# Layer 1 of a graph network: each span gathered once into a ring of spans, and the linear layer folded into the next product

## The edit

Layer 1 gathers each span once. Its rows go to slot m mod 32 of a ring of 32 spans (1564 indirect transfers in place of 1760). VectorE no longer knows a step's rows at build time: at the start of each block it loads 16 slot addresses from `slot_row` into registers (8 for the steps whose scores are made, 8 for those that are weighed) and reads the rows at them. GpSimd frees a slot when the last step of its old span has been weighed (`free_row`), and SyncE turns "spans ready" into "rows of this step ready" (`ready_row`, `rows_rdy`). The sum el+er is made step by step in place of once a block, out of two banks that alternate by step.

Between the layers, Wl·Wge is formed once (`folded`), so the tables of layer 1 come straight from h2T; the product with Wl itself moves to the output stage, where TensorE adds h2·Wl, the residual and the negative part of the leaky function in one bank. GpSimd's subtraction there goes; the output stage loads h2T and xm in place of xh, which is one 128 KB tile more.

```diff
+            def gathers_1():
+                for m in range(NSPAN + LAND):
+                    if m < NSPAN:
+                        old = m - SLOTS
+                        if old >= 0:
+                            if old % ST == 0:
+                                free = nc.values_load_multi_w_load_instructions(
+                                    free_row[0:1, old:min(old + ST, NSPAN)], engines=[mybir.EngineType.Pool],
...
+                            pool.wait_ge(E_["ev_made"], free[old % ST])
+                            pool.sem_inc(S_["gather_free"], 1)
+                        for k in range(2):
+                            pool.indirect_dma_start(
+                                out=rows[1][m // ST % RING[1]][:, 2 * (m % ST) + k, :], out_offset=None, in_=ft_tab,
+                                in_offset=bass.IndirectOffsetOnAxis(ap=srcs[:, m, k:k + 1], axis=0),
+                            ).then_inc(gat[m // ST % 2][m % ST], 16)
+                    n = m - LAND
+                    if n >= 0:
+                        pool.wait_ge(gat[n // ST % 2][n % ST], GAT0 + 32 * (n // (2 * ST) + 1))
+                        pool.sem_inc(S_["span_rdy"], 1)
+                pool.sem_inc(S_["span_rdy"], 1)
...
+            for b in range(NB):                                  # SyncE
+                n = nc.values_load_multi_w_load_instructions(
+                    ready_row[:, b * ST:(b + 1) * ST], engines=[mybir.EngineType.SP], min_val=1, max_val=NSPAN + 1,
...
+                for s in range(ST):
+                    sp.wait_ge(S_["span_rdy"], n[s])
+                    sp.sem_inc(S_["rows_rdy"], 1)
...
-                elif s == 0:
-                    wait(pe, E_["smade"], B.c - 1)
+                else:
+                    p, r = step_at(B, s - 2)
+                    wait(pe, E_["sadd"], 9 * p.n + r + 1)
...
-                        m = mm(bank[2 + B.par][:, c * H:(c + 1) * H], a, qs[:, s, 0:H])
+                        m = mm(bank[2 + s % 2][:, k * H:(k + 1) * H], a, qs[:, s, 0:H])
...
-            def el_er(B):
-                dve.wait_ge(gat[1][B.slot][0], 16 * CH * (B.glap + 1))
-                dve.wait_ge(E_["qexp"], B.c * ST + ST)
+            def el_er(B, s, at):
+                dve.wait_ge(S_["rows_rdy"], B.n * ST + s + 1)
+                dve.wait_ge(E_["qexp"], B.c * ST + s + 1)
+                V.tensor_tensor(hc(sred[:, :])[:, :, 2 * s:2 * s + 2], step_rows(at)[:, :, HV:FTW].rearrange("p c h -> p h c"),
+                                bank[2 + s % 2][:, 0:2 * H].rearrange("p (c h) -> p h c", h=H),
                                 ALU.add).then_inc(E_["sadd"], 1)
...
+                    if layer == 1:
+                        now = slots(first) if B.live else None
+                        lo, hi = max(first - 12, 0), min(first - 4, NS)
+                        then = slots(min(lo, NS - ST)) if lo < hi else None
...
-                    pe.wait_ge(S_["m_cp3"], 2 * u + 2)
-                    turned(5, D, hlT, S_["m_tr3"])
+                    pe.wait_ge(S_["m_cp2"], u + 1)
+                    pe.wait_ge(S_["f_w"], 3)
                     wait(pe, S_["m_fo"], 3 * u)
-                    product(bank[7][:, 0:D + 2 * H], hlT, w_ge, S_["m_mm3"])
+                    product(bank[7][:, 0:D + 2 * H], h2T, w_lge, S_["m_mm2"])
...
-                if on(3, t):
-                    pe.wait_ge(S_["m_cp2"], t - 2)
-                    for k in range(2):
-                        for c in range(2):
-                            m = mm(bank[6][:, k * P:(k + 1) * P], w_l[:, c, k * P:(k + 1) * P],
-                                   h2T[:, c * P:(c + 1) * P], c == 0, c == 1)
-                    m.then_inc(S_["m_mm2"], 1)
...
+            for t in range(NT):                                  # TensorE, output stage
+                k = t % FR
+                o = bank[t % 3][:, 0:D]
+                pe.wait_ge(S_[f"f_in{k}"], 48 * (t // FR + 1))
+                wait(pe, S_["f_out"], t - 2)
+                for c in range(2):
+                    mm(o, fin_h[k][:, c * P:(c + 1) * P], w_l[:, c, :], c == 0, False)
+                mm(o, ident[:, :], fin_xm[k], False, False)
+                pe.wait_ge(S_["f_neg"], t + 1)
+                mm(o, neg, fin_n[t % 3], False, True).then_inc(S_["f_lin"], 1)
```

More of the change, by code:

```diff
@@ L48 @@
 RING = (2, 4)
+SLOTS = RING[1] * ST
+LAND = 4
 FR = 6
@@ L229, in build @@
         recf = carve(LC * 8 * P)
+        last_row = carve(LC * P).bitcast(I32)[0:1, :]
+        free_row = tile_of[:, :].bitcast(I32)[0:1, 0:NSPAN]
+        ready_row = tile_of[:, :].bitcast(I32)[32:33, :]
         rec = recf.rearrange("p (c f) -> p c f", c=LC)
@@ L237, in build @@
         w_2 = carve(FC * D).rearrange("p (k n) -> p k n", k=FC)
-        w_l = carve(2 * D).rearrange("p (k n) -> p k n", k=2)
+        w_lge = carve(2 * (D + 2 * H)).rearrange("p (k n) -> p k n", k=2)
+        w_lt, blr, v_lge = carve(4 * P), carve(2 * P), carve(D + 2 * H)
         w_ge = carve(2 * (D + 2 * H)).rearrange("p (k n) -> p k n", k=2)
-        v_bp, v_g1, v_b1n, v_g2, v_b2n, v_b2, v_al, v_ar = [carve(D) for _ in range(8)]
+        v_bp, v_g1, v_b1n, v_g2, v_b2n, v_b2, v_al, v_ar, v_blr = [carve(D) for _ in range(9)]
         v_b1, v_bl = carve(FC), carve(2)
@@ L244, in build @@
         y, y2, h1, h1T, gT = carve(D), carve(D), carve(D), carve(D), carve(FFN)
-        z, z2, xm, h2, h2T, hlT, xh = [carve(D) for _ in range(7)]
+        z, z2, xm, h2, h2T, xmb = [carve(D) for _ in range(6)]
         fo, wtmp = carve(FTW), carve(D)
         used[0] = 0
-        v_gb = carve(D)
-        fin_in, fin_xh = [[carve(w) for _ in range(FR)] for w in (HV, D)]
-        fin_a, fin_b, fin_p, fin_n, fin_c, fin_o, fin_d = [[carve(w) for _ in range(3)] for w in (D, D, D, D, D, D, 2 * H)]
+        w_l = steps[:, 0:2 * D].rearrange("p (k n) -> p k n", k=2)
+        v_gb = steps[:, 2 * D:3 * D]
+        neg = carve(P)
+        fin_h = [carve(D) for _ in range(FR)]
+        fin_in, fin_xm = [[carve(w) for _ in range(FR)] for w in (HV, D)]
+        fin_a, fin_b, fin_p, fin_n, fin_o, fin_d = [[carve(w) for _ in range(3)] for w in (D, D, D, D, D, 2 * H)]
         dloc, lk, bm = [v[:, :, :].rearrange("p (b s) k -> p b (s k)", s=ST) for v in (dlocs, lks, bms)]
@@ L279, in build @@
         acs = [[sem(f"acs{layer}{p}") for p in range(2)] for layer in range(2)]
-        gat = [[[sem(f"gat{p}_{s}") for s in range(ST)] for p in range(2)],
-               [[sem(f"gath{k}")] for k in range(RING[1])]]
+        gat = [[sem(f"gat{p}_{s}") for s in range(ST)] for p in range(2)]
+        GAT0 = 32 * (NB // 2)
         ROW = 4
@@ L428, in _, with gathers_0 @@
                 rstd(0, S_["q_rstd"], 2 * t, S_["q_rstd"])
[L430 to L436, removed]
+            def gathers_0():
+                for b in range(NB):
+                    B = Blk(b, 0)
                     for c in range(CH):
-                        if c % 2 == 0 and B.n >= ring:
-                            pool.wait_ge(E_["ev_made"], (B.c - ring) * ST + c // 2 + 1)
+                        if c % 2 == 0 and b >= RING[0]:
+                            pool.wait_ge(E_["ev_made"], (b - RING[0]) * ST + c // 2 + 1)
                             pool.sem_inc(S_["gather_free"], 1)
@@ L444, in turn @@
                         pool.indirect_dma_start(
[L445 to L450, removed]
+                            out=rows[0][B.slot][:, c, :], out_offset=None, in_=kv_tab,
+                            in_offset=bass.IndirectOffsetOnAxis(ap=srcs[:, b * ST + c // 2, c % 2:c % 2 + 1], axis=0),
+                        ).then_inc(gat[B.slot][c // 2], 16)
+            def gathers_1():
[6 more added lines that the diff above has]
+                                    free_row[0:1, old:min(old + ST, NSPAN)], engines=[mybir.EngineType.Pool],
+                                    min_val=NS + 1, max_val=2 * NS,
+                                    skip_runtime_bounds_check_because="a span's last step is one of the NS steps")[1]
+                            pool.wait_ge(E_["ev_made"], free[old % ST])
[10 more added lines that the diff above has]
+                pool.sem_inc(S_["span_rdy"], 1)
             pool.wait_ge(S_["x_cp"], 16)
@@ L474, in m_turn @@
                     pool.tensor_tensor(hb, ht, v_bp, ALU.add).then_inc(S_["m_hb"], 1)
+                if on(3, t):
+                    pool.wait_ge(S_["m_dve2"], M2 * (t - 3) + 5)
+                    wait(pool, S_["m_sxm"], 16 * (t - 3))
+                    pool.tensor_tensor(xmb, xm, v_blr, ALU.add).then_inc(S_["m_xmb"], 1)
             m_turns(pool, m_turn)
-            pool.wait_ge(S_["m_sxh"], 16 * NT)
+            pool.wait_ge(S_["m_sxm"], 16 * NT)
+            pool.wait_ge(S_["m_sh2"], 16 * NT)
             pool.wait_ge(S_["m_sft"], 16 * NT)
[L479 to L491, removed]
+            pool.wait_ge(S_["tables"], 6)
+            gathers_1()
+            for t in range(NT):
+                pool.wait_ge(S_["f_att"], t + 1)
```

(104 more changed lines are left out.)

85 lines of the change are left out of this document (47 added, 38 removed).

## What the kernel has to compute

```python
h = jnp.maximum(_layernorm(x, axis=-1), 0.0)
x = x + _L0_gnn_ref(h, ...)      # attention over K[src], V[src], Q[dst]; Wp; layer norms; FFN
h = jnp.maximum(_layernorm(x, axis=-1), 0.0)
x = x + _L1_gnn_ref(h, ...)
...
def _L1_gnn_ref(h, src, dst, W_lin, b_lin, W_gat, attn_l, attn_r, gat_bias):
    h = h @ W_lin + b_lin
    h_in = h
    feat = (h @ W_gat).reshape(N, NUM_HEADS, OUT_DIM)
    el = jnp.sum(feat * attn_l, axis=-1)
    er = jnp.sum(feat * attn_r, axis=-1)
    e = jax.nn.leaky_relu(el[src] + er[dst], 0.2)
    m = jax.ops.segment_max(e, dst, num_segments=N)
    m = jnp.where(jnp.isfinite(m), m, 0.0)
    e = jnp.exp(e - m[dst])
    s = jax.ops.segment_sum(e, dst, num_segments=N)
    a = e / s[dst]
    msg = feat[src] * a[:, :, None]
    out = jax.ops.segment_sum(msg, dst, num_segments=N)
    out = out.reshape(N, NUM_HEADS * OUT_DIM) + gat_bias
    out = jax.nn.leaky_relu(out, 0.01)
    return h_in + out
```

## Where the time went without the edit

| what | value |
| --- | --- |
| median of 3 runs | 7857.36 us |
| the profiled execution's own time | 7819.57 us |
| span of its trace | 7817.8 us |
| TensorE busy over the span | 6210.0 us (79%) |
| VectorE, ScalarE, GpSimd busy | 4787.3, 3363.1, 4063.7 us |
| between the layers, 3600 to 3900 us: TensorE busy, granted clock | 286.51 of 300 us, 1.00 |
| layer 1, 5000 to 6000 us: TensorE busy, granted clock | 817.97 of 1000 us, 0.69 |
| layer 1, 6000 to 7000 us: TensorE busy, granted clock | 791.42 of 1000 us, 0.73 |
| output stage, 7640 to 7660 us: VectorE, GpSimd, TensorE busy | 19.42, 17.66, 0 of 20 us |

### Profiler output for the unedited kernel

How to read it: one execution, slowest core, us unless ns; L and a number is a source line. 1 busy time by engine, 2 the same in 40 slices (tenths; PEclk the granted TensorE clock), 3 DMA queues, 4 the chain that set the end, 5 groups by cost and what they waited for, 6 DMA issues and landing times.

```text
span 7817.8 us, 113440 instructions
## 1 busy us (share of the span) xinstructions
PE 6210.0 (79%) x29186; PEld 4846.8 (62%) x29186; DVE 4787.3 (61%) x11264; ACT 3363.1 (43%) x10542; POOL 4063.7 (52%) x4414
## 2 busy tenths in 40 slices
PE   8878788777878877779999958887788787788780
PEld 5556565555555655568888846666666666666660
DVE  4467778777877877765555524444444444444459
ACT  3444444444444444423333334444444444444443
POOL 1255556555555655523333355555555555555538
PEclk9988889998998989999999967667766767777775
DMA  5677778777787877731111124444444444444436
GB/s 174 206 219 233 229 234 248 237 234 229 240 245 233 247 230 239 237 105 60 59 58 60 59 82 120 121 121 121 122 119 119 121 119 120 126 121 125 122 100 203
DMA packets 591833, 1250.08 MB, mean 160 GB/s; under 512 B 98094, under 2 KB 352386, under 8 KB 591362
## 3 DMA queue, kind: packets, MB, share of 16 engines
q0 software_dynamic: 225280, 713.91, 32.6%
q1 hardware_dynamic: 288656, 280.15, 11.4%
q10 hardware_dynamic: 77426, 250.73, 8.4%
HBM read 915.43 MB, written 328.97 MB: 159 GB/s over the span
## 4 chain that ended last, share of the span: by engine, by line
PE 46%; DVE 17%; issue 15%; another core or an unknown queue 15%; ACT 4%; POOL 2%; ACTq 0%; DMA 0%; SPq 0%; DVEq 0%; POOLq 0%
PE bank L703 40%; PE bank L706 7%; DVE sred L1029 4%; DVE prod L1023 3%; DVE acc L1127 3%; DVE ev L1112 3%; ACT absd L536 1%; POOL Gf L486 1%; DVE S L1038 1%; POOL Gf L491 1%; ACT Gf L681 1%; DVE U L1070 0%; DVE accr L1103 0%; ACT wlf L497 0%
## 5 line engine op out<-in xcount | busy, mean ns | idle before, releaser
L703 PE MATMUL bank<-ev,oh 128*128 128x264 f32 x7040 | 2390.9, 471 | 80.8 <-DVE ev L1112 78.7
L444 POOL DMA_INDIRECT Gf<-ft_tab,srcs x1760 | 1735.6, 986 | 1299.9 <-DVE ev L1112 791.5
L444 POOL DMA_INDIRECT Gf<-kv_tab,srcs x1760 | 1716.3, 975 | 1279.0 <-DVE ev L1112 667.5
L703 PE MATMUL bank<-qs,oht 128*128 128x256 f32 (+1 forms) x7040 | 1658.3, 354 | 190.8 <-issue 142.0
L703 PEld LDWEIGHTS bank<-ev,oh 128*128 128x128 f32 x7040 | 1521.1, 230 | 357.4 <-DVE ev L1112 122.4
L703 PEld LDWEIGHTS bank<-qs,oht 128*128 128x128 f32 x7040 | 1326.4, 233 | 512.4 <-issue 413.5
L497 ACT ACTIVATE oht<-bank 128x512 f32<-128x512 f32 x880 | 524.1, 596 | 2410.1 <-PE bank L706 1185.2
L1127 DVE SCALAR_TENSOR_TENSOR acc<-acc,same,bank 128x264 f32<-128x264 f32 x1540 | 736.2, 478 | 934.0 <-remote 729.9
L703 PE MATMUL bank<-Gf 128*128 128x128 f32 (+3 forms) x7056 | 1280.9, 336 | 5.7 <-DVE Gf L1240 2.7
L1112 DVE TENSOR_TENSOR ev<-Gf,ex 128x528 f32<-128x528 f32 x1760 | 1230.6, 699 | 5.5 <-ACT ex L586 1.6
L703 PEld LDWEIGHTS bank<-Gf 128*128 128x128 f32 x7056 | 1037.6, 192 | 175.7 <-issue 100.9
(11 more groups left out here) (133 smaller groups left out, 5288.2 us busy)
## 6 DMA issues: line engine op xcount, KB each, us to landing
sums<-acc ACTq DMA_DIRECT2D x440, 528.0 KB
qs<-q_tab SPq DMA_DIRECT2D x880, 128.0 KB
Gf<-kv_tab,srcs POOLq DMA_INDIRECT x1760
Gf<-ft_tab,srcs POOLq DMA_INDIRECT x1760
Gf<-sums SPq DMA_DIRECT2D x196, 132.0 KB, 2.2
kv_tab<-Gf SPq DMA_DIRECT2D x98, 260.0 KB, 2.1
Gf<-in_x SPq DMA_DIRECT2D x196, 128.0 KB, 2.2
ft_tab<-Gf SPq DMA_DIRECT2D x98, 136.0 KB, 1.8
```

The lines of the kernel that those rows point to most:

```text
L444: pool.indirect_dma_start(out=rows[layer][B.slot][:, c, :], out_offset=None, in_=tab, in_offset=bass.IndirectOffsetOnAxis(ap=srcs[:, B.n * ...
L703: return nc.tensor.matmul(o, a, r, start=first, stop=end)
```

## Measured

New time over old: 0.9565, so faster.

The kernel after takes 7505.66 us, the median of 4 runs (7471.44 to 7514.57), against 7847.3 us for the kernel before, timed beside it (4 runs). The ratio is 0.9565, with a 95% interval of 0.9532 to 0.9598: faster by 342 us.

A forecast was written before the change was run, and what follows sets the result against it. TensorE was taken as the limit between the layers and as setting layer 1's pace at a clock near 0.7. The sum 7857 - 127 + 35 + 33 = 7798 us gave a forecast of 7795 us, range 7630 to 7970.

The forecast's parts named there:

- The output stage: Output stage: a tile goes from about 1.95 to 2.3 us, with more TensorE work and loads; 35 us on.
- The dropped gathers: Layer 1: gathers fall from 1760 to 1564 but were hidden, as GpSimd idles 432 us of 1000; nothing comes off.
- the register reads and the finer hand-offs: Layer 1: VectorE's 16 register reads and el+er in eight pieces expose 0.3 us a block; 33 us on.
- feared 220: Layer 1, strongest opposite case: reads and hand-offs cost 2 us a block, clock stays low; 220 us on, about 7985 us.
- The fold: Stage between the layers: eight linear-layer instructions and two transposes fewer, 1.35 us a tile on TensorE; 127 us off.

## Afterwards

### Why the prediction was wrong

It forecast 7795 us and a faster kernel; the kernel takes 7505.66 us. By the traces two parts bring the gain, about equal in size: the stage between the layers got 174 us shorter by the fold of the linear layer into the next product, and the edge phase of layer 1 got 161 us shorter, which the runs put on the 196 gathers that it no longer makes. The output stage gives 27 us back.

**The dropped gathers, the step that failed.** The prediction said that GpSimd idles 432 us of 1000, so the gathers were hidden and nothing would come off. That is the step that failed: with layer 1 shorter by 161 us, in place of longer by 33, the prediction's sum comes to 7604 us and lies under its range. In the kernel after, with GpSimd and SyncE loading their wait values one by one, 196 gathers put back into a tile that nothing reads made it slower by 256 us, 1.3 us each (7762.16 against 7506.44 us on the same chip). With 750 gathers left out, and so with stale rows, one run on another chip took 6642.73 us, where the kernel with all of them would take an estimated 7570 to 7584: about 1.25 us each. And with layer 1's edge phase as before and only the fold and the output stage kept, layer 1 took 3002.0 us from its first to its last S, no less than before (2997.2), against 2836.2 with the whole change. The idle share of GpSimd told how long it waits, and not what a gather does to others while it runs.

What the gathers hold up can be seen, if not why. In the stall of layer 1 that was taken apart, VectorE sits idle for 7.2 us ahead of adding a product that TensorE's records show as finished, GpSimd runs gathers back to back, and TensorE's semaphore increments come up to 8.6 us late, the last three within 0.12 us. VectorE sat idle for over 4 us at a stretch 116 times before (602 us in all), 58 times after (339 us), 110 times with the 196 gathers put back (605 us) and once with the 750 left out. In nine of ten such stretches before and after, gathers ran back to back; of stretches as long, taken anywhere in the layer, about half have that. VectorE's wait for that unnamed releaser was 167.4 us of 1000 before, 121.8 after, and 0.4 with half of the gathers.

A stall costs once more behind it. TensorE's records show nothing from 5114.6 to 5121.5 us of the stall that was taken apart. From 5121 to 5125 us the granted clock was 0.50, its lower level of 1.2 GHz, and the four aggregation instructions there took 647 to 787 ns, where the four ahead of the stall took 386 to 490. The mean granted clock of a stretch of 1000 us in layer 1 was 0.69 before, 0.76 after and 1.00 (all at 2.4 GHz) with half of the gathers. The Trainium skill (TensorE: Matmul & The Clock Gate, section on HAM oscillation) describes a kernel whose array cools in each wait, there for a DMA, and starts each round cold; the trace agrees, with 0.50 granted behind a wait for late hand-offs.

Other causes of layer 1's gain fell. The change also makes the sums el+er, from which the scores come, step by step; adding only these to the kernel with the fold, with the 1760 gathers kept, left the time where it was (7695.1 against 7675.83 us, intervals overlapping). It isn't bandwidth either: with the 196 additional gathers cut to rows of 32 bytes the kernel still took 7875.99 us, against the estimated 7570 to 7584 without them. The Trainium skill (DMA: Bandwidth & Descriptors, section SWDGE vs HWDGE vs iDMA) says that GpSimd computes the descriptors of such transfers in software and writes them to rings in SBUF. By that the time of issuing would go with the number of rows, 128 for either size; the trace agrees, with a median of 947 ns of GpSimd for the gather of tiny rows and 949 ns for the full one in the same kernel.

**The cost put on the register reads and the finer hand-offs.** The prediction added 33 us for them, 0.3 us a block, and feared 220. The step-by-step sums alone cost nothing that can be measured. The register reads were not tried alone, but the traces show more than 0.3 us a block: VectorE loads slot addresses twice a block, 0.60 us each time, and is idle for 30.3 us ahead of the sums el+er in a stretch of 39 blocks, 0.8 us a block, where it was idle for 0.0 with step-by-step sums and no register reads. Over 110 blocks that makes some 85 us, an estimate.

**The fold, right in kind, sized too small.** The prediction took 1.35 us off a tile, eight matmul instructions and two transposes, and held TensorE for the limit. TensorE is the limit, but a tile went from 11.32 to 9.45 us, by 1.87. The missing 0.5 us stood in the same rows: 26.5 us over 53 tiles in which TensorE waited for ScalarE's copy of the linear layer's product. That wait went with the product. 98 tiles x 1.87 = 183 us; the stage got 174 us shorter, and where the other 9 went was not traced. With the 174 alone put right the sum would have stayed in the range. The kernel with the fold and the new output stage alone was faster by 147 us (7675.83 against 7823.22), which is 174 less the 27 of the output stage.

**The output stage, right.** The prediction had 2.3 us a tile and 35 us on; it is 2.20 us and 27 us on. It named two causes, TensorE's eight 256-column instructions a tile and the 128 KB more to load. Both show: TensorE is busy for 161.33 us of 180, and what ends VectorE's wait is the load of h2T (89.1 of 180 us), with the DMA engines busy for 0.82 of the stretch. Which of the two sets the pace was not tried.

**Open.** How running gathers keep TensorE's increments from arriving was not found; no run separates what could hold them. Nor is it shown whether the number of gathers costs or their bunching. The 196 put back also lengthened the runs (1539 of 1760 gathers in runs of four or more, 1277 of 1564 without them), and leaving out 750 broke them up (73 of 814). So 1.3 us is a mean price in kernels like these. And 196 gathers more cost 1.3 us each, while the change's own 196 fewer gave 0.82 each (161/196). VectorE's long idle stretches changed by nearly the same in both, 247 us (358 to 605) and 263 us (602 to 339), so some 100 us of the change's gain went elsewhere in its edge phase; the 85 us put to the register reads would fit, but no run without them was made.

### What to carry to other kernels

An engine that is idle for half of the time can still set the pace, if its work holds up others while it runs. Before such work is called hidden, add a little more of it into a dead tile and time it: here an eighth more gave the price, 1.3 us a gather, in one kernel. With indirect gathers, count transfers rather than bytes: gather each row set once, and fetch wider rows in fewer transfers where that can be had.

When an instruction group is removed from the engine that sets the pace, take off the wait ahead of it too: 0.5 of the 1.87 us a tile was that wait.

### What the runs showed of the hardware

- An indirect gather of 128 rows kept GpSimd busy for 0.95 us in the median whether a row had 32 or 1088 bytes (947 and 949 ns), and back to back they started 1.25 us apart. Each one more made the kernel slower by 1.3 us in the mean (256/196), and by about 1.5 with tiny rows, on a base estimated across chips.
- TensorE's records can run ahead of what others see: a product shown as over at 5112.15 us was counted at 5120.71, 8.6 us later, with three increments within 0.12 us. The idle time appears at VectorE as a wait for an unnamed releaser, and at TensorE as a wait for S.
- In the output stage VectorE's multiplication by the reciprocal sums fell from 718 to 424 ns and GpSimd's addition of the bias from 815 to 726 ns (means) once GpSimd's subtraction was gone. In the kernel after the multiplication never runs while GpSimd works, and before it always overlapped GpSimd's work, so the two streams seem to have slowed each other; no run tried it alone. The multiplication in the kernel before (groups by line, 7650 to 7818 us):

```profile
L1278 DVE TENSOR_TENSOR Gf<-Gf 128x256 f32<-128x256 f32 x86 | 61.8, 718 | 2.9
```
